# Moving the second half of a softplus into PSUM, and its VectorE passes to new places in their units

## The chip, the cores and the metric

The kernel runs on one core of a Trainium2 chip. The metric is the device time of one launch in microseconds (us): the median of three runs is 4017.46 us (4017.43 to 4022.0). Engines: PE is TensorE, DVE is VectorE, ACT is ScalarE, POOL is GpSimd, SP issues the DMAs. [...]

## The reference, cut to what matters

Sixteen images of 256 x 32 x 32 pass through two layers: a 7x7 convolution per channel whose weights are computed from the image, and a layer with a selective scan (state-space model) at three resolutions. The change is in one value of the scan layer:

```python
delta = jax.nn.softplus(jnp.einsum('blr,dr->bld', dts, dtw) + dtb)
A = -jnp.exp(Al)
dA = jnp.exp(delta[..., None] * A)
dBx = delta[..., None] * Bs[:, :, None, :] * xt[..., None]
def step(h, inp):
    da, dbx, c = inp
    h = h * da + dbx
    return (h, jnp.einsum('bdn,bn->bd', h, c))
```

The scan runs over pixels in 6 sequences (forward and backward at 32x32, 16x16 and 8x8), for 16 states each. The 8x8 and 16x16 weights are used for both directions.

## The kernel before, in words

**Pipeline.** The work on one image i (scan layer) is laid beside the convolution of image j = i+1 and the weights of image m = i+2. Each engine has its own program: `stages` runs 37 *units* (k = 0 to 36) for such a triple and then a *bridge* to the next image. Fourteen triples run in a loop (L1536), two before and two after it are written out. Nothing reorders the code: on each engine it runs as written, and engines meet by semaphores.

**Units.** Unit 0 is the 8x8 scan, units 1 to 4 the 16x16 scans (two directions, four states each), units 5 to 20 and 21 to 36 the forward and backward 32x32 scans, one state each. In a unit ACT has written the decay exp(delta*A) of both halves into PSUM (`decay`, L1249, tile slot_b, made one unit ahead), POOL has made b*u (`inputs`, L1396 or L1399, tile bx, one unit ahead), DVE scans two halves (`scan`, L589) and multiplies each by C (`weigh`, L598), and POOL adds the product into y one unit later (`gather`, L1431). In units 2 to 5 POOL instead weighs the backward 16x16 product (`weigh`, L1408) and PE adds the states (`flat_add`, L906). PE runs the taps of the convolution (L832) between these things, by a table (`ROOM`, `taps_at`), and ACT its diagonal matrices (`make_row`, L1135).

**Chunks.** softplus(v) is computed in six chunks c of a sequence: 0 (8x8), 1 (16x16), 2 and 3 (halves for the forward 32x32), 4 and 5 (for the backward). A chunk is: PE two matmuls, B and C rows into PSUM bank 0 (L874) and v into bank 1 (L875); ACT copies the rows (`rows`, L1200) for a trip through DRAM, and then four passes on v: |v| (L1204), relu(v) into `delta` (L1205), e = exp(-|v|) (L1207), q = 1+e (L1209); DVE r = (q-1)-e (`chunk_first`, L526); ACT ln q (`chunk_log`, L1215); DVE ln q - r (L534) and the minimum with e (L536, both `chunk_last`); POOL adds this to delta and multiplies u = delta*x (`chunk_low`, L1366, L1368). e, q and r are in the SBUF tiles `es`, `qs` and `rs`, two slots each.

**Places.** Tables say in which unit a step stands: CHUNK_PE {0: 3, 13: 4, 14: 5}, CHUNK_MID {1: 2, 2: 3}, CHUNK_FIRST {14: 4, 15: 5}, CHUNK_LAST {1: 2, 2: 3, 15: 4, 16: 5}. So chunk 3 has its PE and ACT passes in unit 0, `chunk_first` in the middle and `chunk_last` at the end of unit 2. `delta` of chunk 3 is first needed by unit 5, that of chunk 5 by unit 21.

Of the kernel before, what the change touches and what calls it, by code (L numbers as in the profile page):

```python
# [1592 lines left out]
```

## Time and profile before

| what | value |
|---|---|
| median of three runs | 4017.46 us |
| the profiled execution | 4034.78 us, span 4033.0 us |
| granted TensorE clock, mean | 0.882 of full speed |
| PE busy | 3185.3 us (79%) |
| DVE busy | 3157.4 us (78%) |
| POOL busy | 3106.8 us (77%) |
| ACT busy | 2699.4 us (67%) |

The profile is one execution. Three engines are about equally busy, so no share alone names the bound; it changes from stage to stage, and the timelines of one image, which repeat nearly unchanged, have to be read. The rows further down are from one image that begins at 2160 us and, in two cases, from the one that begins at 1447 us. In a timeline the columns are start, duration, engine, line, operation, output <- inputs, shapes and count, and in brackets how long the engine sat idle just before and who ended that.

### The profile page before, as it was taken

Reading aid. Unit: us, or ns where it says so; the run is one execution under the profiler, and the core shown is the slowest. Engines: PE = TensorE matmul, PEld = TensorE weight load, DVE = VectorE, ACT = ScalarE, POOL = GpSimd, SP = SyncE. Lnnn points to the kernel's source line nnn. Section 1 sums busy time; section 2 is a strip of 40 time slices with the busy share of each in tenths; the row PEclk is TensorE's granted clock in tenths of the full one; section 3 lists DMA queues with packets and bytes.
Section 4 is the critical chain, followed back from the end, with each engine's and each line's share of the span. In section 5 each row is a group of like instructions: output and inputs, shape, how many; then the busy total and the mean of one; then the engine's idle time right before and its main releaser. Section 6 shows DMA issues by size and latency. Waiting matters only on the chain. (4 is left out here: it accounts for less than half of the span.)

```text
span 4033.0 us, 54359 instructions
## 1 busy us (share of the span) xinstructions
PE 3185.3 (79%) x13644; PEld 1617.1 (40%) x13644; DVE 3157.4 (78%) x3847; ACT 2699.4 (67%) x6662; POOL 3106.8 (77%) x1588
## 2 busy tenths in 40 slices
PE   6978787987878798787978878798887879878522
PEld 3544344443434444344444434444443444443210
DVE  1068788787878878787887878788787878878787
ACT  4467776766777676777767776676777767676532
POOL 0059688796978969697896969789696887969787
PEclk8998898998889898898989889899888989988765
DMA  1035455553545545454553545455354545535454
GB/s 43 1 111 201 149 183 169 173 201 134 194 156 188 188 157 197 138 194 158 192 198 139 202 137 198 158 189 206 133 203 141 189 163 190 205 119 203 152 185 165
DMA packets 187326, 665.46 MB, mean 165 GB/s; under 512 B 22736, under 2 KB 24672, under 8 KB 186976
## 3 DMA queue, kind: packets, MB, share of 16 engines
q1 hardware_dynamic: 186976, 661.47, 47.4%
q8 instruction: 137, 2.24, 0.2%
q14 instruction: 213, 1.74, 0.1%
HBM read 639.76 MB, written 21.63 MB: 164 GB/s over the span
## 5 line engine op out<-in xcount | busy, mean ns | idle before, releaser
L832 PE MATMUL pconv<-pad,diag 128*128 128x464 f16 (+11 forms) x9408 | 2118.8, 380 | 154.6 <-ACT sg L1049 69.5
L832 PEld LDWEIGHTS pconv<-pad,diag 128*128 128x128 f16 x9408 | 932.8, 100 | 1291.4 <-issue 386.5
L1431 POOL TENSOR_TENSOR y<-y,h 128x1024 f32<-128x1024 f32 (+1 forms) x544 | 1231.3, 2263 | 184.3 <-DVE h L598 180.1
L1249 ACT ACTIVATE slot_b<-delta,nega 128x512 f32<-128x512 f32 (+1 forms) x1280 | 808.7, 640 | 837.3 <-DVE slot_c L589 602.1
L1396 POOL TENSOR_TENSOR bx<-bb,u 128x1024 f32<-128x1024 f32 x512 | 1223.6, 2391 | 0.9 <-DMA bb<-bc_rows 0.8
L589 DVE TENSOR_TENSOR_SCAN slot_c<-slot_b,bx 128x512 f32<-128x512 f32 (+1 forms) x768 | 784.8, 1044 | 219.5 <-POOL bx L1396 118.9
L598 DVE TENSOR_TENSOR h<-slot_c,cb 128x512 f32<-128x512 f32 x1152 | 773.6, 673 | 0.0
L589 DVE TENSOR_TENSOR_SCAN slot_c<-slot_b,slot_c,bx 128x512 f32<-128x512 f32 x512 | 663.7, 1296 | 78.4 <-ACT slot_b L1249 17.5
L1135 ACT ACTIVATE diag<-id,chi 128x128 f16<-128x128 f16 x1568 | 499.4, 387 | 2.3 <-PE pconv L832 1.8
L1135 ACT ACTIVATE diag<-id,clo 128x128 f16<-128x128 f16 x1568 | 497.8, 387 | 0.0
L1366 POOL TENSOR_TENSOR delta<-delta,rs 128x512 f32<-128x512 f32 (+1 forms) x96 | 97.9, 1019 | 313.1 <-DVE rs L536 313.1
L906 PE MATMUL pm<-h,cen 128*128 128x256 f32 x1024 | 251.8, 391 | 24.3 <-POOL h L1408 19.7
L1399 POOL TENSOR_TENSOR bx<-bb,u 128x1024 f32<-128x1024 f32 x64 | 169.1, 2643 | 117.4 <-DMA bb<-bc_rows 116.1
L526 DVE SCALAR_TENSOR_TENSOR rs<-qs,es 128x512 f32<-128x512 f32 (+1 forms) x96 | 121.6, 1267 | 163.2 <-ACT qs L1209 163.2
L906 PEld LDWEIGHTS pm<-h,cen 128*128 128x128 f32 x1024 | 199.2, 196 | 70.9 <-POOL h L1408 25.1
L589 DVE TENSOR_TENSOR_SCAN h<-slot_b,bx 128x256 f32<-128x256 f32 x256 | 161.5, 672 | 39.1 <-POOL y L1431 27.0
L1408 POOL TENSOR_TENSOR h<-h,cb 128x1024 f32<-128x1024 f32 x64 | 150.8, 2357 | 46.6 <-DVE h L589 46.6
L874 PE MATMUL pm<-f,wbc 128*32 128x512 f32 (+1 forms) x192 | 100.1, 608 | 66.5 <-DVE o L629 52.0
L916 PE MATMUL pm<-es,ones 128*128 128x512 f32 (+1 forms) x128 | 68.3, 619 | 102.7 <-ACT es L1262 102.7
L1376 POOL TENSOR_TENSOR f<-f,lnw 128x98 f32<-128x98 f32 x16 | 6.4, 399 | 171.5 <-ACT f L1079 171.5
L736 PE MATMUL pconv<-sg,grp 128*128 128x8 f32 x32 | 9.3, 365 | 148.5 <-DVE sg L457 148.5
L763 PE MATMUL pm<-ident,xh 128*128 128x128 f32 x256 | 47.9, 347 | 95.7 <-ACT ex L1166 81.3
(177 smaller groups left out, 3437.2 us busy)
## 6 DMA issues: line engine op xcount, KB each, us to landing
bb<-bc_rows SPq DMA_DIRECT2D x592, 512.0 KB, 4.5
cb<-bc_rows SPq DMA_DIRECT2D x592, 512.0 KB, 4.3
xr<-in_x SPq DMA_DIRECT2D x16, 1024.0 KB, 7.0
out<-ob SPq DMA_DIRECT2D x16, 1024.0 KB
bc_rows<-rows SPq DMA_DIRECT2D x64, 64.0 KB, 3.4
w<-in_w SPq DMA_DIRECT2D x2, 256.0 KB
wc<-in_wc SPq DMA_DIRECT2D x2, 256.0 KB
...
```

What stands on the lines that cost most here:

```text
L526: nc.vector.scalar_tensor_tensor(er[:, k, 0:n], qs[:, k, 0:n], 1.0, es[:, k, 0:n], ALU.subtract, ALU.subtract).then_inc(ch_err.sem, 1)
L589: ins = nc.vector.tensor_tensor_scan(hv, av, bv, start, ALU.mult, ALU.add)
L598: nc.vector.tensor_tensor(half(h[:, q % HR], b), bank(slot_c, b), half(cb[:, k % CR], b), ALU.mult).then_inc(q_pr.sem, 1)
L832: ins = nc.tensor.matmul(img(bank(pconv, k), W)[:, r0:r1, c0:c1], w, pad[:, t, part, 16 * k + r0 + dy:16 * k + r1 + dy, c0 + dx:c1 + dx], ...
L874: nc.tensor.matmul(bank(pm, 0)[0:2 * NS, 0:n], wbc[:, st, :], f[:, fc:fc + n], start=True, stop=True).then_inc(ch_bc.sem, 1)
L906: ins = nc.tensor.matmul(pm[:, d * L2:(d + 1) * L2], cen[:, :], h[:, q % HR, n * L2:(n + 1) * L2], start=False, stop=n == 3 and q == FLAT[-1])
L1135: ins = nc.scalar.activation(diag[:, r % RING, m, dx, :], id16[:, :], ACT.Copy, scale=(chi, clo)[m][:, t, dy * KK + dx:dy * KK + dx + 1])
L1249: ins = nc.scalar.activation(slot_b[:, o:o + w], delta[:, so + c:so + c + w], ACT.Exp, scale=nega[:, st, n0 + n:n0 + n + 1])
L1396: ins = pool.tensor_tensor(bx[:, k % 2, :], bb[:, k % BR, :], us, ALU.mult)
L1399: ins = pool.tensor_tensor(o, bb[:, k % BR, :].rearrange("p (m l) -> p m l", m=m), us[:, None, :].to_broadcast([P, m, ln]), ALU.mult)
L1408: pool.tensor_tensor(h[:, q % HR, 0:HW], h[:, q % HR, 0:HW], cb[:, k % CR, :], ALU.mult).then_inc(p_pr.sem, 1)
L1431: pool.tensor_tensor(yv, yv, src[:, 0] if len(src.shape) == 3 else src, ALU.add).then_inc(q_y.sem, 1)
```

## The change

For chunks 2 to 5, q = 1+e, ln q and the difference ln q - r are now written into the PSUM bank that held v, in place of `qs` and `rs`; `qs` shrinks and serves chunks 0 and 1 only. So of the three DVE passes each reads one SBUF operand and one PSUM operand. ACT's pass 1+e now waits for its own relu pass too (it overwrites v).

PE's two matmuls of a chunk are split into `chunk_bc` and `chunk_dt`. Chunks 2 and 3 have v in bank 1, chunk 4 in bank 0, chunk 5 in bank 1 (with its rows through bank 1 before). Because the bank stays in use until `chunk_last`, `chunk_dt` of chunk 3 moves from unit 0 to unit 1 and waits for the minimum of chunk 2; ACT's passes on v of chunks 3, 4 and 5 (CHUNK_EXP) stand in units 1, 14 and 15 instead of 0, 13 and 14. On DVE `chunk_first` stands at the begin of units 1, 2, 15 and 16 and `chunk_last` before the last half of the same unit. Users of these banks that come later wait for the minimum and move by a unit: the steps of the dynamic weights (`a_key_` to `a_scale_`) and the norms 2 and 3. ROOM is unchanged.

```diff
-        es, qs, rs = (sb(n, [P, 2, HALF]) for n in ("es", "qs", "rs"))
+        es, rs = (sb(n, [P, 2, HALF]) for n in ("es", "rs"))
+        qs = sb("qs", [P, 2, L2])
...
+        def chunk_bank(c):
+            return bank(pm, 0 if c == 4 else 1)[:, 0:CHUNKS[c][1]]
+        def chunk_q(c):
+            return qs[:, c, 0:CHUNKS[c][1]] if c < 2 else chunk_bank(c)
...
-                nc.vector.scalar_tensor_tensor(er[:, k, 0:n], qs[:, k, 0:n], 1.0, es[:, k, 0:n], ALU.subtract,
+                nc.vector.scalar_tensor_tensor(er[:, k, 0:n], chunk_q(c), 1.0, es[:, k, 0:n], ALU.subtract,
...
-                nc.vector.tensor_tensor(er[:, k, 0:n], qs[:, k, 0:n], er[:, k, 0:n], ALU.subtract).then_inc(ch_sub.sem, 1)
+                rest = er[:, k, 0:n] if c < 2 else chunk_q(c)
+                nc.vector.tensor_tensor(rest, chunk_q(c), er[:, k, 0:n], ALU.subtract).then_inc(ch_sub.sem, 1)
...
-                nc.vector.tensor_tensor(er[:, k, 0:n], er[:, k, 0:n], es[:, k, 0:n], ALU.min).then_inc(ch_min.sem, 1)
+                nc.vector.tensor_tensor(er[:, k, 0:n], rest, es[:, k, 0:n], ALU.min).then_inc(ch_min.sem, 1)
...
                 for q, p in halves_of(k):
-                    if k in CHUNK_MID and (q, p) == halves_of(k)[2]:
-                        chunk_first(i, CHUNK_MID[k])
+                    if k in CHUNK_AT and (q, p) == halves_of(k)[0]:
+                        chunk_first(i, CHUNK_AT[k])
+                    if k in CHUNK_AT and (q, p) == halves_of(k)[-1]:
+                        chunk_last(i, CHUNK_AT[k])
...
+            def chunk_dt(i, c):
+                s, n, fc, st = CHUNKS[c]
+                if c == 1:
+                    pe.wait_ge(ch_pos.sem, ch_pos.at(i, 1))
+                if c == 3:
+                    pe.wait_ge(ch_min.sem, ch_min.at(i, 3))
+                if c in (4, 5):
+                    pe.wait_ge(ch_rows.sem, ch_rows.at(i, c + 1))
+                nc.tensor.matmul(chunk_bank(c), wdelta[:, st, :], f[:, fc:fc + n], start=True, stop=True).then_inc(ch_dt.sem, 1)
...
-                    if k in CHUNK_PE:
-                        chunk(i, CHUNK_PE[k])
+                    if k == 0:
+                        chunk_bc(i, 3)
+                    if k == 14:
+                        chunk_dt(i, 4)
+                        chunk_dt(i, 5)
...
+                if i is not None and k == 1:
+                    chunk_dt(i, 3)
+                    flat_init(i)
...
+                if i is not None and k == 13:
+                    chunk_bc(i, 4)
+                    chunk_bc(i, 5)
...
-                    if k in CHUNK_PE:
-                        chunk_exp(i, CHUNK_PE[k])
+                    if k == 0:
+                        chunk_rows(i, 3)
+                    if k in CHUNK_EXP:
+                        chunk_exp(i, CHUNK_EXP[k])
...
-CHUNK_PE = {0: 3, 13: 4, 14: 5}
 ROWS_OUT = {0: 2, 1: 3, 14: 4, 15: 5}
-CHUNK_MID = {1: 2, 2: 3}
-CHUNK_FIRST = {14: 4, 15: 5}
-CHUNK_LAST = {1: 2, 2: 3, 15: 4, 16: 5}
+CHUNK_EXP = {1: 3, 14: 4, 15: 5}
+CHUNK_AT = {1: 2, 2: 3, 15: 4, 16: 5}
...
-NORM_DVE = {10: 0, 13: 1, 30: 2, 33: 3}
+NORM_DVE = {10: 0, 13: 1, 31: 2, 34: 3}
```

How the order changes on DVE at the end of unit 1 and the begin of unit 2. Before (L589 scan, L598 weigh, L526 `chunk_first`, L534 and L536 `chunk_last`):

```order
L598 TENSOR_TENSOR h<-slot_c,cb 128x512 [waits q_h,c_in1]
L589 SCALAR_TENSOR_TENSOR h<-slot_b,bx 128x256 [waits u_bx,u_ea]
L589 SCALAR_TENSOR_TENSOR h<-slot_b,bx 128x256
L534 TENSOR_TENSOR rs<-qs,rs 128x512 [waits ch_ln]
L536 TENSOR_TENSOR rs<-rs,es 128x512 [waits ch_sub]
L589 SCALAR_TENSOR_TENSOR slot_c<-slot_b,bx 128x256 [waits q_pr,u_bx,u_ea]
```

The same place after the change (L599 scan, L608 weigh, L535 `chunk_first`, L544 and L546 `chunk_last`):

```order
L608 TENSOR_TENSOR h<-slot_c,cb 128x512 [waits q_h,c_in1]
L544 TENSOR_TENSOR pm<-pm,rs 128x512 [waits ch_ln]
L546 TENSOR_TENSOR rs<-pm,es 128x512 [waits ch_sub]
L599 SCALAR_TENSOR_TENSOR h<-slot_b,bx 128x256 [waits u_bx,u_ea]
L599 SCALAR_TENSOR_TENSOR h<-slot_b,bx 128x256
L535 SCALAR_TENSOR_TENSOR rs<-pm,es 128x512 [waits ch_delta,ch_q]
L599 SCALAR_TENSOR_TENSOR slot_c<-slot_b,bx 128x256 [waits q_pr,u_bx,u_ea]
```

`chunk_last` of chunk 2 moved ahead of the last scan of unit 1, and the wait of chunk 3 for q (ch_q) now stands ahead of all of unit 2's scans.

On ACT in unit 1, before (L1204 to L1209 the four passes of chunk 3, L1215 logarithm of chunk 2 and at the end of chunk 3, L1249 decay for unit 2, L1155 and L1162 copies of x):

```order
L1200 ACTIVATE rows<-pm 32x512 [waits ch_out1,ch_bc]
L1204 ACTIVATE es<-pm,vec 128x512 [waits ch_min,ch_dt]
L1205 ACTIVATE delta<-pm,vec 128x512
L1207 ACTIVATE es<-es 128x512 [waits ch_abs]
L1209 ACTIVATE qs<-es 128x512 [waits ch_exp]
L1215 ACTIVATE qs<-qs 128x512 [waits ch_err]
L1249 ACTIVATE slot_b<-delta,nega 128x256 [waits q_h]
```

After (L1231 to L1238 the four passes, L1244 the logarithm, L1278 decay, L1158 diagonal matrices):

```order
L1223 ACTIVATE rows<-pm 32x512 [waits ch_out1,ch_bc]
L1244 ACTIVATE pm<-pm 128x512 [waits ch_err]
L1278 ACTIVATE slot_b<-delta,nega 128x256 [waits q_h]
L1278 ACTIVATE slot_b<-delta,nega 128x256
L1158 ACTIVATE diag<-id,chi 128x128 [waits row_done]
L1158 ACTIVATE diag<-id,chi 128x128 x2
L1278 ACTIVATE slot_b<-delta,nega 128x256 [waits q_h]
L1278 ACTIVATE slot_b<-delta,nega 128x256
L1158 ACTIVATE diag<-id,chi 128x128 x4
L1231 ACTIVATE es<-pm,vec 128x512 [waits ch_min,ch_dt]
L1232 ACTIVATE delta<-pm,vec 128x512
L1234 ACTIVATE es<-es 128x512 [waits ch_abs]
```

The four passes of chunk 3 moved behind both decays of the unit (the second waits for the unit's last scan) and seven diagonal matrices.

On ACT in units 14 to 16, after the change (chunk 4's passes end, its logarithm, then decay and diagonals of unit 15, then chunk 5's passes and its logarithm):

```order
L1238 ACTIVATE pm<-es 128x512 [waits ch_pos,ch_exp]
L1244 ACTIVATE pm<-pm 128x512 [waits ch_err]
L1278 ACTIVATE slot_b<-delta,nega 128x512 [waits q_h]
L1158 ACTIVATE diag<-id,chi 128x128 [waits row_done]
L1158 ACTIVATE diag<-id,chi 128x128 x2
L1278 ACTIVATE slot_b<-delta,nega 128x512 [waits q_h]
L1158 ACTIVATE diag<-id,chi 128x128 x4
L1231 ACTIVATE es<-pm,vec 128x512 [waits ch_min,ch_dt]
```

Before, the passes of chunk 5 stood ahead of the logarithm of chunk 4, one unit earlier.

## Rows read from the trace of the kernel before

**Rows 1.** The page, part 1: busy time, share of the span, instructions.
```profile
PE 3185.3 (79%) x13644; PEld 1617.1 (40%) x13644; DVE 3157.4 (78%) x3847; ACT 2699.4 (67%) x6662; POOL 3106.8 (77%) x1588
```
**Rows 2.** Line L1372, once per image: durations in ns, first and last start.
```profile
L1372 POOL TENSOR_TENSOR sz<-sz,o x16: 2356/2361/2399, 305.3 to 3864.5; 128x1024 f32<-128x1024 f32 x16
```
**Rows 3.** Groups by form on DVE: busy us, mean ns, idle before.
```profile
L598 DVE TENSOR_TENSOR h<-slot_c,cb 128x512 f32<-128x512 f32 x1152 | 773.6, 673 | 0.0
...
L526 DVE SCALAR_TENSOR_TENSOR rs<-qs,es 128x512 f32<-128x512 f32 x64 | 111.3, 1740 | 16.7 <-ACT qs L1209 16.7
L536 DVE TENSOR_TENSOR rs<-rs,es 128x512 f32<-128x512 f32 x64 | 76.9, 1201 | 2.2
...
L534 DVE TENSOR_TENSOR rs<-qs,rs 128x512 f32<-128x512 f32 x64 | 63.7, 995 | 2.6 <-ACT qs L1215 2.5
...
L659 DVE SCALAR_TENSOR_TENSOR slot_b<-slot_b,vec,o 128x512 f32<-128x512 f32 x16 | 12.1, 759 | 0.6
```
**Rows 4.** Timeline of DVE, units 1 to 3.
```profile
2170.07 1.26 DVE L589 TENSOR_TENSOR_SCAN h<-slot_b,bx 128x256 f32<-128x256 f32 x2
...
2173.03 2.47 DVE L589 TENSOR_TENSOR_SCAN slot_c<-slot_b,bx 128x256 f32<-128x256 f32 x4
...
2176.01 2.75 DVE L526 SCALAR_TENSOR_TENSOR rs<-qs,es 128x512 f32<-128x512 f32 x1
...
2182.92 2.43 DVE L589 TENSOR_TENSOR_SCAN slot_c<-slot_b,bx 128x256 f32<-128x256 f32 x4
...
2187.14 1.27 DVE L589 TENSOR_TENSOR_SCAN h<-slot_b,bx 128x256 f32<-128x256 f32 x2 [1.20 <-PE pm L906]
```
**Rows 5.** Timeline of ACT, units 1 and 2.
```profile
2174.05 1.26 ACT L1135 ACTIVATE diag<-id,chi 128x128 f16<-128x128 f16 x4
2175.22 1.90 ACT L1155 ACTIVATE xc<-xn 128x2048 f32<-128x2048 f32 x1
...
2179.04 0.61 ACT L1215 ACTIVATE qs<-qs 128x512 f32<-128x512 f32 x1
```
**Rows 6.** Timeline of PE, units 0 and 1.
```profile
2167.46 1.12 PE L875 MATMUL pm<-f,wdelta 128*128 128x512 f32 x2
...
2173.39 1.02 PE L896 MATMUL pm<-y,cen 128*128 128x512 f32 x2
2174.24 2.55 PE L832 MATMUL pconv<-pad,diag 128*128 128x406 f16 x12
```
**Rows 7.** Timeline of POOL, unit 5.
```profile
2198.47 2.35 POOL L1408 TENSOR_TENSOR h<-h,cb 128x1024 f32<-128x1024 f32 x1 [3.46 <-DVE h L589]
```
**Rows 8.** Timeline of DVE, units 14 to 17.
```profile
2247.99 2.38 DVE L526 SCALAR_TENSOR_TENSOR rs<-qs,es 128x512 f32<-128x512 f32 x1 [0.99 <-ACT qs L1209]
...
2260.12 1.96 DVE L534 TENSOR_TENSOR rs<-qs,rs 128x512 f32<-128x512 f32 x1
2262.12 2.72 DVE L536 TENSOR_TENSOR rs<-rs,es 128x512 f32<-128x512 f32 x1
2264.76 1.22 DVE L589 TENSOR_TENSOR_SCAN slot_c<-slot_b,bx 128x512 f32<-128x512 f32 x1
```
**Rows 9.** Timeline of ACT, chunk 4's first pass and what follows its fourth.
```profile
2245.51 0.69 ACT L1204 ACTIVATE es<-pm,vec 128x512 f32<-128x512 f32 x1 [1.34 <-PE pm L875]
...
2247.86 1.28 ACT L1249 ACTIVATE slot_b<-delta,nega 128x512 f32<-128x512 f32 x2
```
**Rows 10.** Timeline of POOL, units 15 and 17.
```profile
2252.25 2.36 POOL L1431 TENSOR_TENSOR y<-y,h 128x1024 f32<-128x1024 f32 x1 [2.43 <-DVE h L598]
...
2267.56 2.36 POOL L1396 TENSOR_TENSOR bx<-bb,u 128x1024 f32<-128x1024 f32 x1
```
**Rows 11.** Timelines of DVE (this image) and POOL (an earlier one), units 21 to 23.
```profile
2290.55 0.26 DVE L488 COPY fi<-pm 128x98 f32<-128x98 f32 x1 [3.20 <-PE pm L779]
...
1585.60 2.37 POOL L1431 TENSOR_TENSOR y<-y,h 128x1024 f32<-128x1024 f32 x1 [1.73 <-DVE h L598]
```
**Rows 12.** Timeline of ACT, unit 33 of the same image as Rows 4 to 10.
```profile
2348.59 0.28 ACT L1104 ACTIVATE chi<-whi 128x98 f32<-128x98 f16 x1 [5.62 <-DVE xn L512]
```

More of the change, by code:

```diff
@@ L860, in lower, with chunk_bc @@
                 ins.then_inc(b_proj.sem, 1)
-            def chunk(i, c):
+            def chunk_bc(i, c):
                 s, n, fc, st = CHUNKS[c]
+                if c == 0:
+                    pe.wait_ge(b_f.sem, b_f.at(i, 3))
+                else:
+                    pe.wait_ge(ch_rows.sem, ch_rows.at(i, min(c, 4)))
                 if c == 2:
@@ L935, in bridge @@
                 if j is not None:
-                    chunk(j, 0)
+                    chunk_bc(j, 0)
+                    chunk_dt(j, 0)
                 if i is not None:
@@ L940, in bridge @@
                 if j is not None:
-                    chunk(j, 1)
+                    chunk_bc(j, 1)
+                    chunk_dt(j, 1)
                 if i is not None:
@@ L952, in bridge @@
                 if j is not None:
-                    chunk(j, 2)
+                    chunk_bc(j, 2)
+                    chunk_dt(j, 2)
             pre = {5: lambda m: sums1(m, sa, bank(pm, 1), a_sums, a_stats),
                    6: lambda m: sums2(m, sa, bank(pm, 1), a_sums, a_spread),
-                   15: a_key_, 16: lambda m: (a_turn(m, 0), a_turn(m, 1)), 17: lambda m: (a_turn(m, 2), a_turn(m, 3)),
-                   19: a_kt_, 20: a_fi_, 21: a_f2_, 22: a_sum3, 23: a_sum4, 25: a_wg_}
+                   16: a_key_, 17: lambda m: (a_turn(m, 0), a_turn(m, 1)), 18: lambda m: (a_turn(m, 2), a_turn(m, 3)),
+                   20: a_kt_, 21: a_fi_, 22: a_f2_, 23: a_sum3, 24: a_sum4, 26: a_wg_}
             def unit(i, j, m, k):
@@ L994, in unit @@
                 if m is not None and k in pre:
-                    if i is not None and k in (5, 15):
-                        pe.wait_ge(ch_pos.sem, ch_pos.at(i, {5: 4, 15: NCH}[k]))
-                        pe.wait_ge(ch_rows.sem, ch_rows.at(i, {5: 4, 15: NCH}[k]))
+                    if i is not None and k in (5, 16):
+                        pe.wait_ge(ch_min.sem, ch_min.at(i, {5: 4, 16: NCH}[k]))
                     pre[k](m)
+                if i is not None and k == 13:
+                    chunk_bc(i, 4)
+                    chunk_bc(i, 5)
                 if i is not None and k in NORM_PE_YC:
@@ L1199, in chunk_exp @@
                     act.wait_ge(ch_out[k].sem, ch_out[k].at(i, 16 * (c // 2)))
-                nc.scalar.activation(rows[:, k, 0:n], bank(pm, 0)[0:2 * NS, 0:n], ACT.Copy).then_inc(ch_rows.sem, 1)
+                nc.scalar.activation(rows[:, k, 0:n], bank(pm, 1 if c == 5 else 0)[0:2 * NS, 0:n], ACT.Copy).then_inc(ch_rows.sem, 1)
+            def chunk_exp(i, c):
+                s, n, fc, st = CHUNKS[c]
+                k = c % 2
                 act.wait_ge(ch_dt.sem, ch_dt.at(i, c + 1))
@@ L1208, in chunk_exp @@
                 act.wait_ge(ch_exp.sem, ch_exp.at(i, c + 1))
-                nc.scalar.activation(qs[:, k, 0:n], es[:, k, 0:n], ACT.Identity, bias=1.0).then_inc(ch_q.sem, 1)
+                if c >= 2:
+                    act.wait_ge(ch_pos.sem, ch_pos.at(i, c + 1))
+                nc.scalar.activation(chunk_q(c), es[:, k, 0:n], ACT.Identity, bias=1.0).then_inc(ch_q.sem, 1)
             def chunk_log(i, c):
```

62 lines of the change are left out of this document (27 added, 35 removed).

## The prediction

> **What bounds the kernel now.** I first read the page's busy shares: PE, DVE and POOL stand at 77 to 79% [rows 1], so none is the bound by itself. Then I took the period from a line that runs once per image: 305.3 to 3864.5 us over 15 intervals is 237.3 us per image [rows 2]. Then I read the timelines of one whole image, and four stages of it matter here.
>
> B, units 1 to 5: DVE is the bound. POOL stands idle for 3.46 us at its end until DVE's last 16x16 scan is done [rows 7], and from there POOL starts the long run of 32x32 units.
> D, units 14 to 17: DVE again, held partly by ACT and partly by its own long passes. POOL waits 2.43 us for DVE's product at 2252.25 and reaches the input of unit 18 at 2267.56 [rows 10].
> C and E, the 32x32 units before and behind D: POOL works without a gap, about 4.6 us per unit (two passes of 2.36 [rows 10]), and DVE has some 0.7 us of air in each.
> F, unit 33 to the next image: ACT works without a gap from the moment when DVE has added the convolution; it had waited 5.62 us for that [rows 12].
> So a DVE saving counts in B and D, and a DVE wait counts there too.
>
> **What the change removes.** A pass of DVE over 128x512 with both operands in SBUF takes 0.68 us when POOL stands still, but the means are 1740, 1201 and 995 ns [rows 3], and single ones reach 2.75, 2.72, 2.38 and 1.96 [rows 4, 8]: they wait until POOL's 2.36 us pass is over. The product of scan and C, with one operand in PSUM, takes 673 ns as a mean of 1152 with POOL busy 77% of the time and never shows this [rows 1, 3]. I take 0.70 for `chunk_first` and 0.67 for the other two passes; the PSUM form of `chunk_first` nearest by kind has 759 ns [rows 3], so the bounds are 0.67 and 0.76. DVE then loses (1.74-0.70) + (1.20-0.67) + (1.00-0.67) = 1.90 us for each of 4 chunks, 7.6 us per image of busy time. Only what lies on the path of B and D counts.
>
> [...]
>
> **What it adds in B.** Chunk 3's v now can't be computed before chunk 2 is finished, and ACT's four passes on it stand behind unit 1's decays. `chunk_first` of chunk 3 stands ahead of unit 2's scans on DVE. So I follow that chain. PE: the v matmul leaves unit 0, which frees 0.96 us (it holds PE from 2167.46 for 1.12, overlapping the next a little) [rows 6]; the two taps that began at 2174.24 behind the 1.0 us matmul of 2173.39 now begin at 2172.4 and end at 2174.8. Then comes chunk 3's matmul, done at 2175.9. Chunk 2's minimum is ready about 2171.2, so PE doesn't wait for it. ACT: unit 1's last scan ends at about 2172.4 (2170.07 + 1.26 [rows 4], with `chunk_last`, 1.3, now ahead of it and small POOL delays gone), decay 0.86 and four diagonals, 1.26 long [rows 5], make it 2174.6. PE is last. The four passes take 2.48 from the first's start to the start of `chunk_first` (2245.51 to 2247.99 [rows 8, 9]): DVE starts `chunk_first` at 2178.4, after about 6 us of idleness, and the scans at 2179.1 instead of 2173.03. From there to unit 3 it took 9.89 us (2173.03 to 2182.92), of which 2.67 was the long `chunk_first`, now gone [rows 4]: 2179.1 + 7.2 = 2186.3, 3.4 later. The logarithm is no new wait: ACT's two copies of x take 3.82 (2175.22 to 2179.04 [rows 5]), so it ends at 2182.8, and `chunk_last` is reached at 2183.8. In unit 3 DVE waited 1.20 for PE [rows 4]; PE has the same work until there and isn't later, so that wait goes. B: +3.4 - 1.2 = +2.2 us. Bounds: if only ACT held it (2174.6 in place of 2175.9), +0.9; if PE is 1 us later than I think, +3.2.
>
> **What it does in D.** Queued behind DVE's two new waits are unit 15's and 16's scans, the product of the unit before, and with it POOL's addition. Chunk 4: ACT must first write the decay of unit 15, whose second half needs unit 14's last scan, about 2246.4 to 2247.1; PE's matmul, one tap behind the rows, is ready about 2247.4. Plus 2.48: `chunk_first` at 2249.9 (it was 2247.99, but 2.38 long [rows 8]), scans from 2250.6, 0.3 later than before. DVE idles 2.9. Chunk 5: unit 15 with `chunk_last` in it ends its last scan at 2255.0; decay 0.67 and four diagonals lead to 2256.9, the passes to 2259.4 (DVE idle 3.8), the scans to 2260.1 and the product of unit 15 to 2261.9. POOL then has one addition, 2.31, and chunk 5's two passes, 2.57, ahead of the input of unit 18: 2266.8 instead of 2267.56 [rows 10]. The saving there (1.96 + 2.72 of `chunk_last` [rows 8] become 1.3, `chunk_first` likewise) is eaten by two waits. D: -0.7. In an image where POOL happened to be ahead and the passes were short already, the waits would cost about +1.
>
> **E and F.** PE's score `a_key_` now waits for chunk 5's minimum and the whole chain of the dynamic weights sits a unit later, with three taps instead of two in front of its step L779. DVE already waits 3.20 for that step, and in one image seen POOL then stood still for 1.73 [rows 11]. I take +0.5, bounds 0 and 1.7. In F norm 3's passes on DVE (four, some 2.4 us) go behind the addition that ACT waits for, while norm 2's make DVE wait some 0.7 once more; ACT gets norm 3's two passes (1.3) into its gapless stretch. 2.4 - 0.7 - 1.3: -0.3, bounds -1.7 and 0. Copies of rows come earlier or at the same time, and SP's queue is unchanged; POOL's order changes only for two small passes. Both cost nothing.
>
> **Sum.** 2.2 - 0.7 + 0.5 - 0.3 = 1.7 us per image. The last image has no taps and the one before no weights, so I count 15: 25.5 us. The profiled execution, 4034.8, becomes 4060; it lies 17.3 above the median, so the median becomes 4043.
>
> **Rivals.**
> Slower still, PE paces E: PE's idle time around `a_key_` is now spent in one block before it, and with 1.7 in E and 2.4 in B the sum is 3.1 to 3.4 per image, 4068. For it: PE has no gap from unit 19 on, and 3.20 of waiting [rows 11]. Against: as many taps lie behind.
> Faster, ACT is the last everywhere: B +0.8, D -1.2, E 0, F -1.7, which is -2.1 per image, 3986. It decides from the point where chunk 3's matmul is ready before 2174.6. For it: some images start PE's taps nearly 2 us earlier. Against: 24 + 12 matmuls lie between in this image.
> The gain in whole: the waits fall where DVE would wait for POOL anyway, and 7.6 us x 16 come off: 3900. For it is only that the passes are that long; against it that POOL waits for DVE in B and D and not the other way [rows 7, 10]. [...]
>
> **Chances.** My forecast (4020 to 4058) 0.42; PE paces E (4058 to 4090) 0.30; ACT is last (3975 to 4008) 0.20; the whole gain 0.05; the rest lies between. A measurement of this kernel can tell about 0.2%, 8 us, from no change. Slower 0.67, within 0.2% 0.08, faster 0.25. Range 3978 to 4086; the likeliest case alone 4020 to 4058.
>
> **What would show it.** The `chunk_first` group of 128x512 falls to 0.67 to 0.76 us and the two others to 0.67 to 0.70. DVE's idle time before `chunk_first` from ACT rises from 16.7 us over 64 [rows 3] to some 200 us (6 + 2.9 + 3.8 per image). POOL's input of unit 18 follows that of unit 15 sooner by some 0.7. The stretch from the first 16x16 scan to the first 32x32 scan grows by 2. It is wrong if the idle time before `chunk_first` stays under 100 us, if B doesn't grow, or if a new wait shows on POOL in E above 1 us per image.

## The result and the profile after

The changed kernel takes 4076.57 us (median of four runs, 4069.36 to 4081.78), the kernel before 4019.73 us beside it: ratio 1.0138, 95% interval 1.0116 to 1.0161, some 56 us slower. The direction was as forecast, the size was 2.2 times the forecast 25.5 us. The profiled executions differ by less, 4034.78 and 4069.36 us: the first lies high among its runs, the second is the lowest of its four.

The line numbers have moved: `chunk_first` L535, `chunk_last` L544 and L546, scan L599, product L608, chunk_bc L881, chunk_dt L891, rows L1223, the passes on v L1231 to L1238, logarithm L1244, decay L1278, POOL's input L1433 and addition L1468.

The page of the changed kernel, part 1 (compare [rows 1]):

```profile
PE 3147.2 (77%) x13644; PEld 1582.9 (39%) x13644; DVE 3001.5 (74%) x3847; ACT 2709.0 (67%) x6662; POOL 3061.3 (75%) x1588
```

DVE is busy for 156 us less in a kernel that takes longer. The groups by form of the changed kernel show where it went (busy us, mean ns, idle before):

```profile
L1468 POOL TENSOR_TENSOR y<-y,h 128x1024 f32<-128x1024 f32 x512 | 1208.6, 2361 | 272.7 <-DVE h L608 272.6
L546 DVE TENSOR_TENSOR rs<-pm,es 128x512 f32<-128x512 f32 x64 | 44.2, 691 | 2.2
L535 DVE SCALAR_TENSOR_TENSOR rs<-pm,es 128x512 f32<-128x512 f32 x64 | 44.1, 689 | 230.7 <-ACT pm L1238 230.7
L544 DVE TENSOR_TENSOR pm<-pm,rs 128x512 f32<-128x512 f32 x64 | 44.0, 688 | 0.0
```

All three passes take 0.69 us, as worked out, instead of 1.74, 1.20 and 1.00 [rows 3]; 105 of the 192 began while a pass of POOL ran, and the longest of all took 693 ns. But DVE idles 230.7 us before `chunk_first`, and POOL 272.7 us for DVE's products, which had been 180.5.

The stages, as means over the 13 images that have work of all three kinds, in us. B goes from the first 8x8 product to the first 32x32 product, C from there to POOL's input of unit 15, D to the input of unit 18, E to that of unit 33, F to the next image. Each is the difference of two starts in the timelines, and the runs are explained further down.

| kernel | B | C | D | E | F | period | ratio to before, 95% interval |
|---|---|---|---|---|---|---|---|
| before | 39.93 | 41.78 | 24.66 | 71.09 | 60.42 | 237.86 | 1 |
| after | 41.65 | 41.76 | 27.27 | 70.62 | 59.70 | 241.01 | 1.0138 (1.0116 to 1.0161) |
| 1 rows ahead | 41.82 | 41.84 | 25.13 | 70.70 | 59.71 | 239.20 | 1.0092 (1.0070 to 1.0114) |
| 2 SBUF operands | 43.73 | 41.74 | 29.98 | 70.58 | 59.71 | 245.74 | 1.0341 (1.0319 to 1.0363) |
| 3 first pass mid | 41.37 | 41.94 | 27.82 | 70.92 | 59.70 | 241.76 | 1.0128 (1.0108 to 1.0147) |
| 4 units 0 to 2 only | 42.23 | 41.80 | 24.80 | 70.95 | 60.40 | 240.19 | 1.0091 (1.0071 to 1.0111) |
| 5 old places | 40.22 | 41.73 | 23.00 | 72.17 | 59.70 | 236.83 | 0.9945 (0.9926 to 0.9965) |
| 6 old places, 4 and 5 | 40.02 | 41.74 | 23.09 | 72.17 | 59.70 | 236.72 | 0.9959 (0.9945 to 0.9973) |
| 7 rows, mid, copies | 39.81 | 42.06 | 25.34 | 70.72 | 59.71 | 237.64 | 0.9983 (0.9970 to 0.9997) |
| 8 shift only | 40.78 | 41.76 | 24.02 | 70.56 | 59.70 | 236.82 | 0.9967 (0.9952 to 0.9982) |
| 9 as 5, taps to 16 | 40.73 | 41.73 | 22.89 | 73.09 | 59.71 | 238.14 | 0.9993 (0.9982 to 1.0003) |
| 10 all PSUM, taps to 16 | 40.41 | 41.89 | 22.86 | 72.96 | 59.71 | 237.83 | 0.9984 (0.9974 to 0.9994) |
| 11 as 8, taps to 16 | 39.97 | 41.72 | 24.18 | 71.91 | 59.71 | 237.49 | 1.0024 (1.0008 to 1.0040) |
| 12 as 5, taps behind fi | 40.83 | 41.77 | 22.62 | 75.47 | 60.35 | 241.04 | 1.0088 (1.0065 to 1.0110) |
| 13 all PSUM | 40.28 | 41.84 | 22.86 | 71.97 | 59.71 | 236.67 | 0.9940 (0.9920 to 0.9960) |
| 14 as 13, taps behind fi | 40.55 | 41.84 | 22.95 | 75.88 | 60.35 | 241.56 | 1.0089 (1.0063 to 1.0116) |

Two of these means hide separate levels. Before the change, D is 25.1 us in ten of the 13 images and 23.1 in three, and E is 70.6 to 70.8 in ten and 72.0 to 72.4 in three.

B grew by 1.7 (2.2 was forecast), C by nothing; E and F fell by 0.5 and 0.7. D grew by 2.6, where -0.7 was forecast. The timelines of the changed kernel in units 13 to 15 of one image show how. PE:

```profile
2265.26 2.48 PE L840 MATMUL pconv<-pad,diag 128*128 128x512 f16 x6 [4.03 <-DVE xn L521]
2267.67 2.09 PE L881 MATMUL pm<-f,wbc 128*32 128x512 f32 x4
2269.70 1.35 PE L840 MATMUL pconv<-pad,diag 128*128 128x390 f16 x6
2270.89 1.88 PE L891 MATMUL pm<-f,wdelta 128*128 128x512 f32 x4
```

ACT in the same stretch:

```profile
2269.02 0.59 ACT L1223 ACTIVATE rows<-pm 32x512 f32<-32x512 f32 x1 [6.23 <-PE pm L881]
2269.80 0.59 ACT L1223 ACTIVATE rows<-pm 32x512 f32<-32x512 f32 x1 [0.19 <-PE pm L881]
2270.30 1.28 ACT L1278 ACTIVATE slot_b<-delta,nega 128x512 f32<-128x512 f32 x2
2271.95 0.69 ACT L1231 ACTIVATE es<-pm,vec 128x512 f32<-128x512 f32 x1 [0.37 <-PE pm L891]
...
2273.76 0.60 ACT L1238 ACTIVATE pm<-es 128x512 f32<-128x512 f32 x1
```

DVE:

```profile
2263.92 1.28 DVE L521 SCALAR_TENSOR_TENSOR xn<-pconv,csc,xn 128x1024 f32<-128x1024 f32 x1 [0.24 <-DVE o L641]
2265.12 1.22 DVE L599 TENSOR_TENSOR_SCAN slot_c<-slot_b,bx 128x512 f32<-128x512 f32 x1
...
2268.25 0.68 DVE L608 TENSOR_TENSOR h<-slot_c,cb 128x512 f32<-128x512 f32 x1
2274.39 0.69 DVE L535 SCALAR_TENSOR_TENSOR rs<-pm,es 128x512 f32<-128x512 f32 x1 [5.47 <-ACT pm L1238]
```

POOL (compare [rows 10]):

```profile
2264.41 2.34 POOL L1433 TENSOR_TENSOR bx<-bb,u 128x1024 f32<-128x1024 f32 x1
...
2276.97 2.35 POOL L1468 TENSOR_TENSOR y<-y,h 128x1024 f32<-128x1024 f32 x1 [5.23 <-DVE h L608]
...
2291.05 2.35 POOL L1433 TENSOR_TENSOR bx<-bb,u 128x1024 f32<-128x1024 f32 x1
```

Follow it backwards. POOL waits 5.23 us for a product that stands behind `chunk_first`. DVE idles 5.47 for q. ACT had idled 6.23 us for the rows of chunk 4. PE's matmuls for these rows stand in the changed order behind all taps of unit 13, and one tap is the first of the second half of the convolution: it may begin only when DVE has added the first half (L521, 2263.92 + 1.28). PE stood 4.03 us there. Before, the matmuls were ahead of that tap, and ACT copied the rows of chunk 4 here (image at 2160 us, 83.5 us after its begin, where it is now 87.7):

```profile
2243.58 0.59 ACT L1200 ACTIVATE rows<-pm 32x512 f32<-32x512 f32 x1 [2.63 <-PE pm L874]
```

### The profile page after: what moved, and what is told of

Same layout as the page of the kernel before. It is cut to its first block and busy times, and to the rows that moved or that the text cites. A ratio compares the mean times of both kernels' runs of the same rounds, so it can differ in the third digit from the quotient of the medians.

```text
span 4067.6 us, 54301 instructions
## 1 busy us (share of the span) xinstructions
PE 3147.2 (77%) x13644; PEld 1582.9 (39%) x13644; DVE 3001.5 (74%) x3847; ACT 2709.0 (67%) x6662; POOL 3061.3 (75%) x1588
## 3 DMA queue, kind: packets, MB, share of 16 engines
q14 instruction: 213, 1.74, 0.1%
## 5 line engine op out<-in xcount | busy, mean ns | idle before, releaser
L840 PEld LDWEIGHTS pconv<-pad,diag 128*128 128x128 f16 x9408 | 922.2, 100 | 1343.4 <-issue 356.0
L1468 POOL TENSOR_TENSOR y<-y,h 128x1024 f32<-128x1024 f32 (+1 forms) x544 | 1218.9, 2241 | 276.4 <-DVE h L608 272.6
L1278 ACT ACTIVATE slot_b<-delta,nega 128x512 f32<-128x512 f32 (+1 forms) x1280 | 809.6, 641 | 860.6 <-DVE slot_c L599 584.0
L1433 POOL TENSOR_TENSOR bx<-bb,u 128x1024 f32<-128x1024 f32 x512 | 1208.7, 2362 | 1.5 <-DVE slot_c L599 0.6
L599 DVE TENSOR_TENSOR_SCAN slot_c<-slot_b,bx 128x512 f32<-128x512 f32 (+1 forms) x768 | 784.1, 1043 | 238.2 <-POOL bx L1433 127.2
L608 DVE TENSOR_TENSOR h<-slot_c,cb 128x512 f32<-128x512 f32 x1152 | 773.6, 673 | 0.0
L599 DVE TENSOR_TENSOR_SCAN slot_c<-slot_b,slot_c,bx 128x512 f32<-128x512 f32 x512 | 663.4, 1296 | 73.7 <-ACT slot_b L1278 17.1
L1158 ACT ACTIVATE diag<-id,chi 128x128 f16<-128x128 f16 x1568 | 499.2, 386 | 2.9 <-PE pconv L840 2.4
L1158 ACT ACTIVATE diag<-id,clo 128x128 f16<-128x128 f16 x1568 | 497.5, 386 | 0.0
L1436 POOL TENSOR_TENSOR bx<-bb,u 128x1024 f32<-128x1024 f32 x64 | 157.3, 2458 | 120.7 <-DMA bb<-bc_rows 119.4
L758 PE MATMUL pm<-xh,wk 128*49 128x512 f32 x128 | 95.6, 918 | 173.4 <-DVE rs L546 170.5
L535 DVE SCALAR_TENSOR_TENSOR rs<-pm,es 128x512 f32<-128x512 f32 x64 | 44.1, 689 | 230.7 <-ACT pm L1238 230.7
L599 DVE TENSOR_TENSOR_SCAN h<-slot_b,bx 128x256 f32<-128x256 f32 x256 | 161.2, 671 | 28.3 <-POOL y L1468 26.9
L1223 ACT ACTIVATE rows<-pm 32x512 f32<-32x512 f32 (+1 forms) x96 | 46.7, 486 | 144.3 <-PE pm L881 142.2
L881 PE MATMUL pm<-f,wbc 128*32 128x512 f32 (+1 forms) x192 | 102.0, 634 | 18.1 <-DVE o L641 8.6
```

Of the source, the lines that this page charges most:

```text
L599: ins = nc.vector.tensor_tensor_scan(hv, av, bv, start, ALU.mult, ALU.add)
L608: nc.vector.tensor_tensor(half(h[:, q % HR], b), bank(slot_c, b), half(cb[:, k % CR], b), ALU.mult).then_inc(q_pr.sem, 1)
L840: ins = nc.tensor.matmul(img(bank(pconv, k), W)[:, r0:r1, c0:c1], w, pad[:, t, part, 16 * k + r0 + dy:16 * k + r1 + dy, c0 + dx:c1 + dx], ...
L881: nc.tensor.matmul(bank(pm, 1 if c == 5 else 0)[0:2 * NS, 0:n], wbc[:, st, :], f[:, fc:fc + n], start=True, stop=True).then_inc(ch_bc.sem, 1)
L1158: ins = nc.scalar.activation(diag[:, r % RING, m, dx, :], id16[:, :], ACT.Copy, scale=(chi, clo)[m][:, t, dy * KK + dx:dy * KK + dx + 1])
L1278: ins = nc.scalar.activation(slot_b[:, o:o + w], delta[:, so + c:so + c + w], ACT.Exp, scale=nega[:, st, n0 + n:n0 + n + 1])
```

## The experiments

**1: rows ahead.** The changed kernel with PE's two matmuls of rows behind the first tap of unit 13.

```diff
+                    if k == 13:
+                        chunk_bc(i, 4)
+                        chunk_bc(i, 5)
                     if k == 14:
                         chunk_dt(i, 4)
...
-                if i is not None and k == 13:
-                    chunk_bc(i, 4)
-                    chunk_bc(i, 5)
```

> The changed kernel with one edit: PE's two matmuls for the B and C rows of chunks 4 and 5 (chunk_bc) stand behind the first tap of unit 13, not behind all of that unit's taps. Theory: stage D (units 14 to 17) costs 27.2 us per image against 25.1 before because these matmuls wait behind taps that wait for DVE's addition of the convolution (PE idle 4.03 us), so that ACT idles 6.23 us for the rows and chunk 4's first DVE pass 5.47 us. Then DVE's idle time before that pass falls from 5.5 to about 3 us, D falls to 24.5 to 25.1, and the time falls by 2.1 to 2.7 us x 15 = 31 to 40 us below the changed kernel's, to about 1.004 to 1.006 of the kernel before. Rival (the passes' place behind unit 15's decay is the whole wait, PE's place is nothing): D stays at 27, ratio 1.013 to 1.015.

Ratio 1.0092 (1.0070 to 1.0114): 18 us less than the changed kernel. D fell from 27.27 to 25.13, the upper end of what was expected (which called 25.1 the value before; that is the level of most images, the mean is 24.66), and the idle time of PE's weight loads before taps that the trace puts down to the addition from 73.8 us to 1.7. In the time it was half of the 31 to 40 us. `chunk_first` of chunk 4 still waited 4.16 us (as a mean of the 13 images 3.94, against 6.08 in the changed kernel):

```profile
2256.39 0.69 DVE L535 SCALAR_TENSOR_TENSOR rs<-pm,es 128x512 f32<-128x512 f32 x1 [4.16 <-ACT pm L1238]
```

PE in this run: the rows now come early, but v of chunk 4 has its bank only when they are copied, and two taps lie between, which took 3.45 us:

```profile
2247.04 2.62 PE L881 MATMUL pm<-f,wbc 128*32 128x512 f32 x4 [2.25 <-DVE o L641]
2249.59 3.45 PE L840 MATMUL pconv<-pad,diag 128*128 128x512 f16 x12
2252.88 1.88 PE L891 MATMUL pm<-f,wdelta 128*128 128x512 f32 x4
```

So PE's place is 2.1 us of D. The rival has a part too: with the same operands, and the passes in their old places, D is 23.0 (run 5), another 2.1 less. That comparison also changes the banks of chunks 4 and 5, so it is less clean than the first.

**2: SBUF operands.** The changed order, with q, ln q and the difference in `qs` and `rs` as before.

```diff
-            return qs[:, c, 0:CHUNKS[c][1]] if c < 2 else chunk_bank(c)
+            return qs[:, c % 2, 0:CHUNKS[c][1]]
...
-                rest = er[:, k, 0:n] if c < 2 else chunk_q(c)
+                rest = er[:, k, 0:n]
```

> The changed kernel with its order untouched, but q, ln q and the difference back in the SBUF tiles qs and rs for all chunks. This prices the operands alone. Theory (a pass with two SBUF operands waits for POOL's running pass, and DVE's time counts in B and D): the three 128x512 groups go from 0.69 us back to 1.0 to 1.7 us each and the time rises by 1 to 3 us per image over the changed kernel, ratio 1.017 to 1.025 of the kernel before. Rival (the passes now stand where POOL is waiting for DVE anyway, so they are short even with SBUF operands): the groups stay under 0.9 us and the ratio stays at 1.013 to 1.015; then the operands bought nothing and the moves cost all of it.

Ratio 1.0341 (1.0319 to 1.0363), more than either theory had. By groups (the columns as above):

```profile
L546 DVE TENSOR_TENSOR rs<-rs,es 128x512 f32<-128x512 f32 x64 | 110.3, 1723 | 2.2
L535 DVE SCALAR_TENSOR_TENSOR rs<-qs,es 128x512 f32<-128x512 f32 x64 | 89.9, 1405 | 233.4 <-ACT qs L1238 233.4
L544 DVE TENSOR_TENSOR rs<-qs,rs 128x512 f32<-128x512 f32 x64 | 44.7, 699 | 0.0
```

With the order held, the operands are worth 2.0% (1.0341 against 1.0138), some 80 us: 4.7 us of the period, 2.1 in B and 2.7 in D. The moves, the later weights' steps and norms and the waits for the banks among them, therefore cost 3.4% while the operands are in SBUF. The split holds for this order alone: with the passes back in their old places (those of chunks 4 and 5 at least) the operands give 0.2 to 0.4% (runs 5, 8 to 11 and 13). The size of both is what the sum of the prediction couldn't show, since it netted the two inside each stage.

**3: first pass in the middle.** `chunk_first` of chunk 3 back ahead of the third half of unit 2 (`halves_of(k)[0]` becomes `[2]` there).

> The changed kernel with one edit: chunk 3's first DVE pass stands in the middle of unit 2 (ahead of its third half) as in the kernel before, not at the unit's begin; operands in PSUM. Theory (DVE's wait at the begin of unit 2, 4.53 us in one image, is what costs stage B 1.8 us per image): two scans and a product, 3.1 us, now run inside the wait; the wait falls to about 1.4 us, B falls by 2 to 3 us per image, 30 to 45 us in all, ratio 1.003 to 1.007. Rival (the next release, ACT's logarithm behind its copies of x, or PE's additions, is as late): B falls by under 1 us per image, ratio over 1.010.

Ratio 1.0128 (1.0108 to 1.0147), the rival: B fell by 0.3. The idle time before `chunk_first` fell by 30 us, and 27.0 us came up before `chunk_last`, for ACT's logarithm:

```profile
L544 DVE TENSOR_TENSOR pm<-pm,rs 128x512 f32<-128x512 f32 x64 | 44.1, 689 | 27.0 <-ACT pm L1244 27.0
L535 DVE SCALAR_TENSOR_TENSOR rs<-pm,es 128x512 f32<-128x512 f32 x64 | 44.1, 689 | 200.5 <-ACT pm L1238 200.5
```

**4: units 0 to 2 only.** Chunks 4 and 5, the weights' steps and the norms as before; chunks 2 and 3 as changed (CHUNK_EXP {1: 3, 13: 4, 14: 5}).

> Only half of the change: chunks 2 and 3 as changed (PSUM operands, new places in units 0 to 2), chunks 4 and 5 with their operands, places and the later steps of weights and norms as in the kernel before. Theory (B costs 1.8 to 2.2 us per image, D about 2.1, E and F give 0.5 to 1 back): 27 to 33 us over the kernel before, ratio 1.006 to 1.008. Rival (all of the loss sits in units 14 to 17): ratio 0.999 to 1.002. Rival (all of it sits in units 1 to 5, and D's growth is absorbed later): ratio 1.012 or more.

Ratio 1.0091 (1.0071 to 1.0111), 37 us, between the theory's 33 and the rival's 48. B is 42.23, 2.3 over before, near the 2.2 forecast. The rest of the change adds 0.5% to it: 2.5 in D, less 1.0 in E and F and 0.6 in B.

**5 and 6: old places.** The passes where they stood before. Chunk 2 stays in SBUF, so chunk 3 needs no wait for it; chunk 4 has v in bank 1, chunk 5 in bank 0 behind its own rows. The weights' steps and norms keep the change's unit. In run 6 chunk 3 has SBUF operands too.

```diff
-            return bank(pm, 0 if c == 4 else 1)[:, 0:CHUNKS[c][1]]
+            return bank(pm, 0 if c == 5 else 1)[:, 0:CHUNKS[c][1]]
...
-            return qs[:, c, 0:CHUNKS[c][1]] if c < 2 else chunk_bank(c)
+            return qs[:, c % 2, 0:CHUNKS[c][1]] if c < 3 else chunk_bank(c)
...
-CHUNK_EXP = {1: 3, 14: 4, 15: 5}
+CHUNK_EXP = {0: 3, 13: 4, 14: 5}
+CHUNK_MID = {1: 2, 2: 3}
+CHUNK_FIRST = {14: 4, 15: 5}
+CHUNK_LAST = {1: 2, 2: 3, 15: 4, 16: 5}
```

> PSUM operands without the moved passes. Chunks 3, 4 and 5 keep q, the logarithm and the difference in PSUM; all passes stand in the units of the kernel before. To make that possible chunk 2 keeps its SBUF operands (it is done before v of chunk 3 may overwrite bank 1, so that chunk 3 needs not wait for it), chunk 4 has v in bank 1 and chunk 5 in bank 0 behind its own rows. The later steps of weights and norms stay one unit later, as in the change. Theory (the operands by themselves give some 5 us per image in the changed order, which with SBUF operands was 80 us slower, and the moves take 8 to 9 us): nearly without new waits D falls below 25.1 us to 23.1 to 24.5, B by 1 to 2, E and F together by 0.6; 35 to 55 us under the kernel before, ratio 0.986 to 0.991. Rival (before's waits in B and D are ACT's and POOL's as much as DVE's, so the short passes are absorbed): ratio 0.996 to 1.000.

> As the kernel with old places, but only chunks 4 and 5 have PSUM operands; chunks 2 and 3 keep SBUF. It separates stage D from B. Theory: D falls by 0.8 to 2 us per image, B stays as in the kernel before (40 us from the 8x8 product to unit 5), E and F fall by 0.6: ratio 0.990 to 0.995. Rival: D stays at 25.1 and only E and F show: ratio 0.997 to 0.999.

Ratios 0.9945 (0.9926 to 0.9965) and 0.9959 (0.9945 to 0.9973). Run 5 is faster than both kernels, but by half of what was expected; run 6 lies between its theory and its rival. D fell to 23.0, as expected, and E rose from 70.6 in the changed kernel to 72.2. DVE now waits 5.06 us for PE's product L789 (`fi`, [rows 11] show the same wait at 3.20):

```profile
3226.32 0.26 DVE L497 COPY fi<-pm 128x98 f32<-128x98 f32 x1 [5.06 <-PE pm L789]
```

The timeline of PE in run 5:

```profile
3212.80 3.65 PE L781 MATMUL pm<-dg,ex 49*128 49x49 f32 x16 [3.23 <-DVE dg L489]
3216.38 6.40 PE L842 MATMUL pconv<-pad,diag 128*128 128x406 f16 x18
3222.62 3.67 PE L789 MATMUL pm<-kt,xg 128*128 128x49 f32 x32
```

Windows of the same run (stretch, its length, busy time of PE, PEld, DVE, ACT and POOL, the granted clock as a share of full speed, DMA share, GB/s):

```profile
3205.00:3210.00 5.00, 4.57 (x23) 1.93 (x20) 4.25 (x5) 4.56 (x12) 5.00 (x3) 1.00 0.73 237
3210.00:3215.00 5.00, 2.20 (x11) 2.20 (x11) 4.77 (x8) 4.55 (x12) 5.00 (x4) 0.66 0.71 243
3215.00:3220.00 5.00, 5.00 (x17) 2.77 (x18) 4.48 (x6) 2.41 (x6) 5.00 (x4) 0.50 0.61 229
3220.00:3225.00 5.00, 5.00 (x31) 3.50 (x30) 1.26 (x2) 2.20 (x7) 5.00 (x3) 0.82 0.68 194
```

PE idled 3.23 us, and then the clock was 0.50, and the three taps ahead of the awaited product took 6.40 us; the same number behind it took 4.04. In run 8, where PE idled 0.80 at that place, the three took 5.45 and DVE waited 2.45.

The images of run 5 show that this wait is what E gives back. In five of the 13 PE idled 1.9 to 2.1 us before L781, the three taps took 5.1 to 5.4, DVE waited 2.4, and E is 70.6 as in the changed kernel. In seven PE idled 3.2, the taps took 6.4 to 6.5, DVE waited 5.0 to 5.2, and E is 73.1 to 73.7. The remaining one has 2.2, 6.5, 4.0 and 72.1. The idle time alone isn't the reason, since in run 8 it goes up to 2.3 us and the taps never took more than 5.45.

**7: B repaired.** Run 1 with both first passes in the middle of units 1 and 2, and ACT's two copies of x moved ahead of unit 1's decays (`keep_x` behind the logarithm, `copy_x` behind the first decay).

> The kernel of the first run (rows of chunks 4 and 5 ahead) with stage B repaired too: first DVE passes of chunks 2 and 3 in the middle of units 1 and 2, and ACT's two copies of x (3.8 us), which stood between chunk 3's passes and its logarithm, moved ahead of unit 1's decays, where ACT idles 2.05 and 1.31 us. Theory (in B DVE's wait and then ACT's late logarithm are the cost; moving only the DVE pass moved 27 us of waiting from the first pass to the second): B falls by 2 to 3 us per image against 41.7, ratio 0.997 to 1.002. Rival (B is set by something else, such as PE's additions or POOL's products): B falls by under 1 us, ratio above 1.005.

Ratio 0.9983 (0.9970 to 0.9997): the theory. B is 39.81, 2.0 less than in run 1, though the period fell by 1.6 only, which is 23 us over 15 images where the medians of runs 1 and 7 differ by 37. Chunk 3's pass moved alone had given 0.3 in B (run 3). That the rest is the copies, which held up the logarithm, is argued from run 3's 27.0 us; neither the copies nor chunk 2's pass were moved by themselves.

**8: shift only.** The kernel before with the weights' steps and norms 2 and 3 one unit later.

> The kernel before with one part of the change alone: the steps of the dynamic weights from the score on, and norms 2 and 3, stand one unit later; the softplus chunks are untouched. Theory (E lost 0.1 to 0.5 and F 0.46 us per image in the changed kernel's trace through this): 8 to 14 us faster, ratio 0.9965 to 0.998. Rival (as predicted before the result, E costs 0.5 and F gives 0.3): ratio 0.9995 to 1.002.

Ratio 0.9967 (0.9952 to 0.9982), 13 us faster; E and F are 70.56 and 59.70. This side effect of the change is a gain by itself.

**9 to 11: taps into PE's idle time.** Three taps, one of unit 17 and two of unit 20, move to unit 16, ahead of the score (not of unit 19, as the first expectation below has it: that unit keeps its number of taps): in run 9 on run 5, in run 10 on all four chunks in PSUM (run 7's units 0 to 4 and run 5's units 13 to 17), in run 11 on run 8.

```diff
-ROOM ... 16: -10, 17: -12, 19: -4, 20: -10,
+ROOM ... 16: 10, 17: -12, 19: -10, 20: -24,
```

> The kernel with old places and PSUM operands for chunks 3 to 5, with three taps of the convolution moved from units 17, 19 and 20 to unit 16 (ROOM). In its trace D fell to 23.0 us per image but E rose from 70.6 to 72.2: PE idles 8.4 us for the minimum of chunk 5, then is late with the product that DVE waits 5.1 us for, and POOL stands for 2.05 us. Theory (what the short passes win in D is given back there, because PE sits idle in one block before the score): three taps, 3.9 us, move into that idle time; DVE's wait falls to 1 to 2 us, E to 70.6, the period by 1 to 1.6 us, ratio 0.989 to 0.992. Rival (PE is the bound over the whole image, so time won in E comes back in B at units 1 to 5, which vary from 39 to 41 us): E falls, B rises, ratio 0.994 to 0.996.

> All four chunks with PSUM operands: units 1 to 5 as in the kernel with its first passes in the middle and its copies of x ahead (B 39.8 us there), units 13 to 17 as in the kernel with old places (D 23.0 us there), and the same three taps moved as in the run beside it. Theory (the stages add): B 39.8, D 23.0, E 70.6, period 235 to 236, ratio 0.989 to 0.993 and not slower than the run beside it by more than 0.1%. Rival (chunk 3's wait for the minimum of chunk 2 makes B a little longer than with chunk 2 in SBUF): 0.1 to 0.4% slower than the run beside it.

> The kernel before with the weights' steps and norms one unit later and the same three taps moved; softplus untouched in SBUF. Against the two runs beside it this prices the PSUM operands with PE's late product out of the way. Theory: the taps alone give little here (POOL did not wait in E in this order), ratio 0.995 to 0.998, and the PSUM kernels beside it are 0.4 to 0.8% faster (D 23.0 against 24.0 us, short passes in B). Rival (the taps are what counts, the operands nothing): all three within 0.2% of each other.

A miss: 0.9993, 0.9984 and 1.0024. E rose instead of falling. PE's idle time before the score fell from 8.36 to 4.87 us, but before L781 it rose from 3.23 to 5.20, since fewer taps lay there. The timeline of PE in run 9:

```profile
3228.39 3.65 PE L781 MATMUL pm<-dg,ex 49*128 49x49 f32 x16 [5.20 <-DVE dg L489]
3231.98 6.25 PE L842 MATMUL pconv<-pad,diag 128*128 128x406 f16 x18
3238.06 3.67 PE L789 MATMUL pm<-kt,xg 128*128 128x49 f32 x32
```

The product is as late as in the image of run 5 above, because what lies behind the wait again takes as long (6.25 us against 6.40). The mean of E rose because all 13 images are now like that (DVE waits 4.5 to 5.2 us, E 72.6 to 73.3), and the five short ones are gone. But the three runs share their taps, so they price the operands, with the waits for the banks that they need: 0.3 to 0.4% (12 to 16 us), with intervals that don't touch. With the taps of before the same comparison (runs 5 and 13 against 8) gives 0.2 to 0.3%, with intervals that overlap.

**12 to 14.** In run 12 two taps of unit 21 go behind that product (ROOM 21: -18, 22: 12, 23: 16) on run 5; run 13 is run 10 with the taps of before; run 14 is both.

> The kernel with old places and PSUM operands for chunks 3 to 5 (0.9945), with two taps moved from unit 21 to units 22 and 23, behind the product that DVE waits 5.06 us for in unit 22; they stand in a stretch where PE's granted clock is 0.5 and take some 2.1 us each there. Theory (in E the late product is what gives back D's gain): DVE's wait for it falls by 3 to 4.2 us to 1 to 2, POOL's 2.0 us of standing go, E falls from 72.2 to 70.6, ratio 0.988 to 0.992. Rival (PE is the bound over the whole image): E falls and B, units 0 to 4, grows by as much, ratio 0.993 to 0.997.

> All four chunks in PSUM as in the 0.9984 run, but with the taps where the kernel before has them. Theory (the three taps moved to unit 16 cost 0.4 to 0.5%, as they did with chunk 2 in SBUF: 0.9993 against 0.9945): ratio 0.993 to 0.995. Rival (the taps' price depends on chunk 2's order): ratio 0.997 or more.

> The same with the two taps of unit 21 moved behind the awaited product. Theory: as the first of these runs, within 0.15% of it, 0.988 to 0.992. Rival (PE over the whole image): no more than 0.1% better than the kernel beside it without this move.

Runs 12 and 14 are misses, 1.0088 and 1.0089. The timeline of PE in run 12:

```profile
3266.89 3.65 PE L781 MATMUL pm<-dg,ex 49*128 49x49 f32 x16 [3.23 <-DVE dg L489]
3270.47 2.43 PE L842 MATMUL pconv<-pad,diag 128*128 128x406 f16 x6
3272.69 6.90 PE L789 MATMUL pm<-kt,xg 128*128 128x49 f32 x32
3279.39 6.97 PE L842 MATMUL pconv<-pad,diag 128*128 128x435 f16 x24
```

Windows of run 12, columns as for run 5:

```profile
3270.00:3275.00 5.00, 5.00 (x21) 3.74 (x20) 4.48 (x7) 1.58 (x3) 5.00 (x3) 0.50 0.59 205
3275.00:3280.00 5.00, 5.00 (x24) 4.69 (x24) 0.71 (x3) 0.49 (x1) 5.00 (x3) 0.50 0.49 184
```

With one tap between, the product itself fell into the low clock and took 6.90 instead of 3.67 us, and the clock was still 0.50 in the window that ends 13 us after L781 had begun. DVE waited 4.28 there and 3.50 for the next product, and E rose to 75.5.

Run 13 came out as its theory said, 0.9940 (0.9920 to 0.9960). Its period, 236.67, is the shortest of all. It and run 5 can't be told apart, and against run 8 their intervals overlap (the periods of runs 5, 8 and 13 are 236.83, 236.82 and 236.67); that they beat the kernel before and after is clear.

## Why the prediction was right in sign and short in size

- **The passes' durations.** Right: 0.70 and 0.67 forecast, 0.69 measured. The wait for POOL shows in the traces where both operands are in SBUF. In the kernel before, 107 of the 192 passes of 128x512 began while a pass of POOL ran: 106 of them ended 0.54 to 0.60 us after that pass, and one, begun 0.02 us ahead of its end, 0.55 us after the next. The 85 others took 0.66 to 0.69 us. In run 2 (means of 1405, 699 and 1723 ns) 31, 16 and 48 of 64 began so, and all 95 ended 0.54 to 0.55 us after POOL's pass. With one operand in PSUM the wait is gone: in the changed kernel the 105 that began so took 0.68 to 0.69 us, and 56 of them ended before POOL's pass did. Apart from that wait the two kinds take the same to within 0.03 us: 0.68 to 0.69 with the PSUM operand, and in the kernel before 0.66 to 0.69 for the 74 passes that met no pass of POOL. The pass of 2.75 us that began at 2176.01 [rows 4] ended 0.55 us after this one of POOL:

```profile
2175.84 2.37 POOL L1408 TENSOR_TENSOR h<-h,cb 128x1024 f32<-128x1024 f32 x1
```

- **Idle time before `chunk_first`.** Some 200 us forecast, 230.7 measured. As means of the 13 images: 5.04 in B (6 forecast), 6.08 for chunk 4 (2.9), 3.67 for chunk 5 (3.8).
- **B: +2.2.** Right, 1.7 (2.3 in run 4). One link was wrong without harm: I had PE last, 1.3 us behind ACT; in the image at 2181 us ACT's decay and diagonals were last.
- **C.** Nothing was forecast, nothing came.
- **D: -0.7.** This is the step that failed. "PE's matmul, one tap behind the rows, is ready about 2247.4" took it that the rows come when they came before, and the sentence behind E and F says so: "Copies of rows come earlier or at the same time", at no cost. They come 5.8 us later after the image's begin (88.5 instead of 82.7, means of 13 images), of which B's growth is 1.7. The diff puts `chunk_bc` of both chunks behind the unit's taps, and one of these waits for DVE's addition of the convolution. Measured +2.6. Run 1 gives 2.1 of it back, by as much as chunk 4's wait falls (6.08 to 3.94). Of the 1.2 that then still lie between D (25.13) and the forecast (24.66 - 0.7), 1.0 is that wait against the 2.9 of the forecast: in run 1 v's matmul stands behind two taps, not one. The bound that I gave for D on that side, +1, was too narrow: I never priced the wait that sits between the rows' old and new place.
- **E: +0.5.** Wrong in sign, -0.5. I let the wait of 3.20 for `fi` grow with one more tap ahead of it; in the changed kernel it is 2.44, and the images in which E was 72.0 to 72.4 (three of 13; POOL stood still in the one seen, [rows 11]) are gone. Run 8 shows that the shift alone gives 0.5 in E.
- **F: -0.3.** Right in sign, -0.7.
- **The sum** was 1.7 per image and is 3.15. The factor 15 was too large: in the two traces the 14 images of the loop add 44.6 us, and the start and the last two images take 10.0 less, so the spans differ by 34.6. The medians differ by 56, because the trace before lies 15 us above its median and the one after 7 below.
- **The rivals.** "PE paces E" had the nearest time (4068), by luck: PE's idle time did gather in one block before the score (12.2 us in each image), but E fell all the same. Only in runs 5, 6 and 9 to 14 does E grow through PE. "ACT is last everywhere" and "the whole gain" did not come. For the whole gain the runs say how far off it was: with the passes in their old places the operands give 0.2 to 0.4%, 9 to 16 us, and not 7.6 us x 16.

What stays open: why B takes from 39 to 42 us in different images of one kernel, and how E could keep D's gain. Both tries to take PE's late product out of the way missed. And no run shows why the last two images take 7.6 us less in the changed kernel, or how much of the operands' 2.0% in the changed order comes from POOL's passes falling elsewhere.

## What to carry to other kernels

Price an operand change and its moves apart: the operands were worth 2.0% in this order and the moves cost 3.4%, and only a run with the new order and the old operands shows it. Name the order with the price: in the old places the same operands were worth 0.2 to 0.4%. Of a moved matmul ask which waits it is put behind, on its own engine too: every tap between the old and the new place is a place where another engine's handover can stand. And where PE waits longer or shorter, read from the windows at which clock the matmuls behind the wait run (0.50 in run 12, where the product took 6.90 us instead of 3.67), before an awaited product is put among them.
